# Value products in four quarters of TensorE, in the banks of T, with T's eviction behind them

## The chip, the cores and the metric

The kernel runs on one core of a Trainium2 chip. The metric is the time of one execution on the device, in microseconds (us). The core's engines run their own instruction streams and meet through semaphores: TensorE (PE; its weight loads appear as PEld), VectorE (DVE), ScalarE (ACT), GpSimd (POOL), and SyncE (SP), which here issues DMAs only.

## The reference

There are 16384 samples of 50 tokens with 64 numbers each. Each sample has a domain of eight, with its own query weights and its own layer-norm scale and bias. Per sample there is one attention of two heads, a residual product, a ReLU and a layer norm:

```python
keys = jnp.einsum('bfe,eo->bfo', inputs, W_key)
values = jnp.einsum('bfe,eo->bfo', inputs, W_Value)
querys = jnp.einsum('bfe,beo->bfo', inputs, W_Query_domains[idx])
scores = jnp.einsum('bihd,bjhd->bhij', q, k) / np.sqrt(HD)
attn = jax.nn.softmax(scores, axis=-1)
out = jnp.einsum('bhij,bjhd->bihd', attn, v).reshape(b, f, e)
out = jax.nn.relu(out + jnp.einsum('bfe,eo->bfo', inputs, W_Res))
# mean and variance over the 64 numbers, scale and bias of the domain
```

## The kernel before

Samples are sorted by domain through indices, in groups of ten of one domain. A *chunk* is one group: five pairs of samples, one sample of a pair on partitions 0 to 63 and the other on 64 to 127. An *iteration* (loop index t) handles five chunks, one in each *slot* u = 0 to 4, and a *block* is five iterations (25 chunks of five pairs). There are 66 blocks, so 330 iterations, with some more around them in which only a part of the stages runs.

Everything is a software pipeline written out by hand. Each engine has a function `body(t, on)` with its instructions of one iteration in the order of the slots, and semaphores with counts say what must be done first. On an engine what stands first in its stream is done first. The stages of a chunk, each a slot or more behind the one before:

- T (L831, slot u): the tokens times the matrix that joins query and key weights of the domain. Four products, one for each quarter of TensorE's array (64 rows times 64 columns), into the two banks of `ps_t2`. ACT evicts both banks at once to `t_sb` (L712).
- Scores (L819, one slot later): five products, one per pair, into `ps_s`. They wait for T's eviction, and for VectorE's subtraction of the chunk before, which frees `ps_s`.
- Values (L840, in the same slot as the scores, behind the next chunk's T): ten products of 64 columns into `ps_v`, for each pair one in the upper left and one in the lower right quarter. ACT evicts them in two parts to `vbd` (L723).
- Softmax: VectorE's maximum and subtraction (L605, L610), ACT's exponential (L728); one slot later VectorE's sum and reciprocal (L590, L593) and POOL's product (L397), called normalisation below.
- Transposes of the probabilities (L790, three slots behind T), evicted by ACT (L675); product with the values (L800, four slots behind), on top of the residual product (L857); ACT's ReLU out of `ps_y` (L683).
- Layer norm, an iteration at a time: SP fetches `yst`, PE transposes it back in three lumps in slots 2 to 4 (L849), VectorE centres it (L558, L562), ACT squares it; POOL does a Newton step (L442 to L449, slot 3), and scale and bias (`affine`, L380 and L384, in slots 4 and 0).
- Input: POOL gathers the rows of the iteration (L368, slot 3), ACT reorders them (L692, slot 1), and PE transposes the ten planes in three lumps of 4, 3 and 3 (L776, `x_turn`) into the one bank `ps_xt`, which ACT evicts to `xt` (L655, `x_out`). Lump 0 is at the end of slot 2, lump 1 in slot 3 between scores and T, lump 2 at the end of slot 3; a lump waits for the eviction of the one before. SP then loads `xbd` and `xsw` (the same tokens with the two samples of a pair swapped) from `xt`. At a block's start SP waits for all of the block's x evictions (L305).

In a slot PE's order is: transposes of probabilities, product with the values, wait for what T will need (L809 to L811), scores, T, values, back transposes, residual product. The waits of L809 to L811 are for T's weights and loads and for T's eviction, and stand ahead of the scores, though the scores do not use them.

Of the kernel before, what the change touches and what calls it, by code (L numbers as in the profile page):

```python
# [30 lines left out]
HD = E // H  # L31
# [15 lines left out]
XT_LUMPS = [(0, 4), (4, 3), (7, 3)]  # L47
# [58 lines left out]
def build(nc, x, ids, w_q, w_k, w_v, w_res, ln_scale, ln_bias, out):  # L106
# [12 lines left out]
    with ExitStack() as ctx:  # L119
# [3 lines left out]
        def sem(name):  # L123
            return ctx.enter_context(nc.semaphore(name))

        ps_s, ps_pt, ps_v, ps_y, ps_bk, ps_xt = (
            ctx.enter_context(nc.psum_tensor(n, [P, 512], F32))
            for n in ("ps_s", "ps_pt", "ps_v", "ps_y", "ps_bk", "ps_xt"))
        ps_t2 = ctx.enter_context(nc.psum_tensor("ps_t2", [P, 2, 512], F32))
        ps_t = ps_t2[:, 0, :]  # L130

        a_banks = [(ps_t2[:, 1, :], ps_xt), (ps_y, ps_bk)]
# [4 lines left out]
        wv = sb("wv", [P, E])  # L137
# [113 lines left out]
        def _(sp):  # L251
# [5 lines left out]
            for s in range(2):  # L257
                for r in range(H):
                    h = r ^ s
                    c0 = r * E + s * HD  # L260
                    sp.dma_start(wv[s * E:(s + 1) * E, r * HD:(r + 1) * HD],
                                 w_v[:, h * HD:(h + 1) * HD]).then_inc(S["wvr_in"], 16)
# [30 lines left out]
            def body(t, on):  # L293
                for u in range(U):
# [331 lines left out]
        def _(act):  # L626
# [13 lines left out]
            act.wait_ge(S["wvr_in"], 8 * 16)  # L640
# [4 lines left out]
            def x_out(t, g, on):  # L645

                f0, nf = XT_LUMPS[g]
                act.wait_ge(S["xt_mm"], t * 3 + g + 1)
                if "lag" in on and g == 0:
# [3 lines left out]
                    for b in range(len(X_LOADS)):  # L653
                        act.wait_ge(xb_in[b], (t - 5) * 64)
                nc.scalar.activation(  # L655
                    xt[:, bass.ds(t // ITS % 2 * NP, NP), bass.ds(t % ITS * FI + f0, nf)],
                    ps_xt[:, 0:nf * NP].rearrange("p (f q) -> p q f", f=nf), ACT.Copy).then_inc(S["xt_ev"], 1)
# [11 lines left out]
            def body(t, on):  # L669
                for u in range(U):  # L670
# [17 lines left out]
                    if "xt" in on and u == 1:  # L688

                        act.wait_ge(S["x_in"], (t + 1) * 32)  # L690
                        ge(act, S["xt_mm"], t * 3)
# [14 lines left out]
                    if "xt" in on and u == 4:  # L706
                        x_out(t, 2, on)
                    if "front" in on:
                        c, b = chunk(t, u), BUF3[u]
                        act.wait_ge(S["t_mm"], c + 1)  # L710
                        ge(act, S["s_mm"], c - AGO3[u] + 1)
                        nc.scalar.activation(t_sb[:, b, :, :, :],  # L712
                                             ps_t2[:, :, 0:HW_].rearrange("p r (q i) -> p q r i", q=PC),
                                             ACT.Copy).then_inc(S["t_ev"], 1)
                    if "xt" in on and u == 3:
                        x_out(t, 1, on)
                    if lagged(on, u, 1):
# [3 lines left out]
                        for s in range(2):  # L721
                            r = slice(s * E, s * E + F)
                            last = nc.scalar.activation(  # L723
                                vbd[r, b, :, :, s, :],
                                ps_v[r, 0:PC * E].rearrange("p (q h d) -> p q h d", q=PC, h=H), ACT.Copy)
# [3 lines left out]
                                             ).then_inc(S["e_exp"], 1)  # L729

# [4 lines left out]
        def _(pe):  # L735
# [35 lines left out]
            def x_turn(t, g):  # L771

                f0, nf = XT_LUMPS[g]
                ge(pe, S["xt_ev"], t * 3 + g)
# [115 lines left out]
```

## Time and profile before

| | |
|---|---|
| three runs, median (lowest to highest) | 8059.48 us (8056.24 to 8061.28) |
| profiled execution: its time, its span | 8058.88 us, 8057.1 us |
| PE busy | 7541.8 us (94%) |
| DVE, ACT, POOL busy | 6243.0, 6194.4, 5754.3 us (77%, 77%, 71%) |
| mean granted clock of TensorE | 0.980 of full speed |

Busy time is the time in which an engine has an instruction in work; overlapping records count once. PE's records overlap, so a PE that is busy is not yet a PE at its peak, and its share alone does not say that it sets the end. A product of float32 numbers shows as two records. The time of the execution is longer than its span by what lies ahead of the first and behind the last instruction.

### The profile page before, as it was taken

The numbers are of one execution on the slowest core, as the hardware profiler recorded it, in microseconds if no ns is written. First come the engines' busy times: TensorE is split into PE (matmuls) and PEld (weight loads), VectorE is DVE, ScalarE is ACT, GpSimd is POOL, SyncE is SP. The second block draws the span as 40 slices with busy tenths as digits, with TensorE's granted clock in tenths as the row PEclk, the third lists the DMA queues.
The fourth block names the chain that finished last, engine by engine and source line by source line (L and its number), as shares of the span: only waits on it lengthen the run. The fifth ranks groups of instructions, "written<-read, shape, count | busy, mean of one in ns | idle before, by whom it ended". The sixth has DMA issues, their size and how long they took to land.

```text
span 8057.1 us, 332122 instructions
## 1 busy us (share of the span) xinstructions
PE 7541.8 (94%) x114183; PEld 6336.5 (79%) x114183; DVE 6243.0 (77%) x10883; ACT 6194.4 (77%) x12559; POOL 5754.3 (71%) x6421
## 2 busy tenths in 40 slices
PE   5999999999999999999999999999999999999995
PEld 4888788788888888888888888888888888888884
DVE  5677777777777777777777777777777777777776
ACT  2787777777777777777777777777777777777774
POOL 1477777777777777777777777777777777777777
PEclk8999999999999999999999999999999999999997
DMA  2455555555555555555555555555555555555553
GB/s 49 123 152 150 147 148 151 149 148 153 148 151 150 149 147 149 154 147 148 151 152 147 152 148 151 146 153 148 150 151 149 148 150 150 151 145 154 150 139 97
DMA packets 2028855, 1166.77 MB, mean 145 GB/s; under 512 B 1607056, under 2 KB 1945112, under 8 KB 2028819
## 3 DMA queue, kind: packets, MB, share of 16 engines
q1 hardware_dynamic: 1921107, 742.45, 36.7%
q0 software_dynamic: 107712, 423.86, 16.6%
q8 instruction: 20, 0.33, 0.0%
q14 instruction: 16, 0.13, 0.0%
HBM read 220.91 MB, written 216.28 MB: 54 GB/s over the span
## 4 chain that ended last, share of the span: by engine, by line
POOL 43%; issue 40%; DVE 8%; PE 5%; POOLq 2%; DMA 1%; ACT 1%; SPq 0%; DVEq 0%; ACTq 0%
POOL n_sb L380 12%; POOL o_sb L384 12%; DVE n_sb L579 6%; POOL e_sb L397 5%; POOL out_y L409 5%; POOL xin L368 4%; POOL nw L442 1%; PE ps_s L819 1%; POOL rstd L449 1%; POOL nw L444 1%; PE ps_y L800 1%; POOL gb_sb L429 1%; PE ps_t L831 1%; POOL x_idx L361 1%; PE ps_v L840 1%
## 5 line engine op out<-in xcount | busy, mean ns | idle before, releaser
L397 POOL TENSOR_TENSOR e_sb<-e_sb,sm 100x500 f32<-100x500 f32 x1650 | 1906.1, 1155 | 1409.5 <-DVE sm L593 1393.2
L819 PE MATMUL ps_s<-xbd,t_sb 128*100 128x100 f32 x16500 | 1856.9, 260 | 185.4 <-DMA xsw<-xt 131.0
L819 PEld LDWEIGHTS ps_s<-xbd,t_sb 128*100 128x100 f32 x16500 | 1586.9, 168 | 291.6 <-issue 216.4
L712 ACT ACTIVATE t_sb<-ps_t 128x500 f32<-128x500 f32 x1650 | 964.3, 584 | 897.5 <-PE ps_t L831 897.5
L605 DVE TENSOR_REDUCE mx<-ps_s 100x10 f32<-100x500 f32 x1650 | 1110.6, 673 | 494.5 <-PE ps_s L819 473.2
L723 ACT ACTIVATE vbd<-ps_v 50x320 f32<-50x320 f32 x3300 | 1418.4, 430 | 38.7 <-PE ps_v L840 19.2
L590 DVE TENSOR_REDUCE sm<-e_sb 100x10 f32<-100x500 f32 x1650 | 1104.9, 670 | 391.0 <-ACT e_sb L728 351.2
L840 PEld LDWEIGHTS ps_v<-wv,xbd 64*50 64x50 f32 x33000 | 1183.1, 124 | 241.1 <-issue 12.4
L800 PE MATMUL ps_y<-pt_sb,vbd 114*64 114x50 f32 x33000 | 1306.5, 226 | 0.0
L800 PEld LDWEIGHTS ps_y<-pt_sb,vbd 114*64 114x64 f32 x33000 | 1097.7, 138 | 211.8 <-issue 3.7
L728 ACT ACTIVATE e_sb<-e_sb 100x500 f32<-100x500 f32 x1650 | 1027.4, 623 | 262.8 <-DVE e_sb L610 228.9
L840 PE MATMUL ps_v<-wv,xbd 64*50 64x64 f32 x33000 | 1219.4, 218 | 0.0
L380 POOL TENSOR_TENSOR n_sb<-n_sb,gb_sb 125x640 f32<-125x640 f32 x660 | 1018.9, 1544 | 255.6 <-DVE n_sb L579 252.8
L610 DVE TENSOR_TENSOR e_sb<-ps_s,mx 100x500 f32<-100x500 f32 x1650 | 1119.7, 679 | 56.6
L831 PE MATMUL ps_t<-xbd,a_sb 64*64 64x250 f32 x6600 | 1071.5, 402 | 5.8 <-DMA xsw<-xt 5.8
L384 POOL TENSOR_TENSOR o_sb<-n_sb,gb_sb 125x640 f32<-125x640 f32 x660 | 1022.0, 1548 | 73.2
L831 PE MATMUL ps_t<-xsw,a_sb 64*64 64x250 f32 x6600 | 1072.0, 402 | 0.0
L675 ACT ACTIVATE pt_sb<-ps_pt 114x500 f32<-114x500 f32 x1650 | 968.7, 587 | 133.1 <-PE ps_pt L790 97.3
L857 PE MATMUL ps_y<-xt,wres 128*128 (+1 forms) x3300 | 1055.3, 402 | 0.6 <-ACT yt L683 0.6
L790 PE MATMUL ps_pt<-ident,e_sb 100*114 100x100 f32 x8250 | 1001.9, 252 | 34.7 <-POOL e_sb L397 3.4
L790 PEld LDWEIGHTS ps_pt<-ident,e_sb 100*114 100x114 f32 x8250 | 839.3, 135 | 219.2 <-POOL e_sb L397 142.9
L558 DVE TENSOR_REDUCE lsum<-ps_bk 125x6 f32<-125x384 f32 (+1 forms) x990 | 595.6, 602 | 489.6 <-PE ps_bk L849 486.4
(109 smaller groups left out, 9956.1 us busy)
## 6 DMA issues: line engine op xcount, KB each, us to landing
yst<-yt SPq DMA_DIRECT2D x330, 625.0 KB
xbd<-xt SPq DMA_DIRECT2D x1320, 125.0 KB
xsw<-xt SPq DMA_DIRECT2D x1320, 125.0 KB
a_sb<-a_tab SPq DMA_DIRECT2D x1650, 64.0 KB, 3.7
xbd<-xt SPq DMA_DIRECT2D x660, 62.5 KB
xsw<-xt SPq DMA_DIRECT2D x660, 62.5 KB
xin<-in_x,x_idx POOLq DMA_INDIRECT x660, 4.0
out_y<-o_sb,o_idx POOLq DMA_INDIRECT x660
```

The costliest lines, as they stand in the source:

```text
L380: nc.gpsimd.tensor_tensor(nv, nv, gam, ALU.mult).then_inc(S["gam_done"], 1)
L384: nc.gpsimd.tensor_tensor(ov, nv, bet, ALU.add).then_inc(S["o_done"], 1)
L397: nc.gpsimd.tensor_tensor(v, v, r, ALU.mult).then_inc(S["e_norm"], 1)
L590: nc.vector.tensor_reduce(out=sm[0:TOK, b, :], in_=e_sb[0:TOK, b, :, 0:F], axis=AX_X, op=ALU.add).then_inc(S["sum_done"], 1)
L605: nc.vector.tensor_reduce(out=mx[0:TOK, b, :], in_=sv, axis=AX_X, op=ALU.max).then_inc(S["max_done"], 1)
L610: nc.vector.tensor_tensor(e_sb[0:TOK, b, :, 0:F], sv, m, ALU.subtract).then_inc(S["sub_done"], 1)
L723: last = nc.scalar.activation(vbd[r, b, :, :, s, :], ps_v[r, 0:PC * E].rearrange("p (q h d) -> p q h d", q=PC, h=H), ACT.Copy)
L790: last = nc.tensor.transpose(ps_pt[0:ROWS, q * TOK:(q + 1) * TOK], e[:, q * 2 * E:q * 2 * E + ROWS], ident[0:TOK, 0:TOK])
L800: last = nc.tensor.matmul(ps_y[h * E:(h + 1) * E, q * F:(q + 1) * F], vbd[0:ROWS, b, q, h, :, :].rearrange("p s d -> p (s d)"), pt_sb[0:RO ...
L819: last = nc.tensor.matmul(ps_s[0:TOK, q * TOK:(q + 1) * TOK], t_sb[:, BUF3[b], q, :, :].rearrange("p r i -> p (r i)"), xbd[:, b, q, :, :]. ...
L831: last = nc.tensor.matmul(ps_t2[e * E:(e + 1) * E, r, 0:HW_], a_sb[k, u, r ^ e, :], xs, start=True, stop=True)
L840: last = nc.tensor.matmul(ps_v[s * E:s * E + F, q * E:(q + 1) * E], xbd[k, b, q, s, :], wv[k, :], start=True, stop=True)
```

## The change

The bank of `ps_v` is given up. The values go to T's banks: `ps_t2` has four banks, of which the first two hold T in columns 0 to 249 and 640 to 889 and the values in columns 320 to 639, three pairs in the first bank and two in the second; the last two banks hold the x transposes, four planes in a bank. The ten value products use all four quarters: for pairs 0, 1 and 2 both samples are multiplied on the upper rows, for pairs 3 and 4 on the lower, one of the two taken from `xsw`. `wv` holds the weights twice for that, with four more loads ahead of the loop. As T and the values share banks, ACT evicts T only when the values of the slot are done (`v_mm`), and then evicts the values and takes the exponential. On PE the conditions of T and the eviction of the last values are waited for ahead of the fifth score product, not of the first. The x transposes are two lumps of five; the second stands behind the values of slot 3, and its eviction behind the exponential of slot 3.

```diff
-XT_LUMPS = [(0, 4), (4, 3), (7, 3)]
+XT_LUMPS = [(0, 5), (5, 5)]
+V_PAIRS = [(0, 1, 2), (3, 4)]
+V0, T1 = 512 - 3 * E, 512 + 2 * E
...
+        ps_tv = ps_t2[:, :, :].rearrange("p a c -> p (a c)")
+        ps_xt = ps_t2[:, 2:4, :]
+        ps_v = ps_tv[:, V0:T1].rearrange("p (q e) -> p q e", e=E)
...
-                        sp.wait_ge(S["xt_ev"], t // ITS * (ITS * 3))
+                        sp.wait_ge(S["xt_ev"], t // ITS * (ITS * 2))
...
-                    if "xt" in on and u == 4:
-                        x_out(t, 2, on)
                     if "front" in on:
                         c, b = chunk(t, u), BUF3[u]
                         act.wait_ge(S["t_mm"], c + 1)
+                        ge(act, S["v_mm"], c)
                         ge(act, S["s_mm"], c - AGO3[u] + 1)
...
-                    if "xt" in on and u == 3:
-                        x_out(t, 1, on)
...
                         nc.scalar.activation(e_sb[0:TOK, b, :, 0:F], e_sb[0:TOK, b, :, 0:F], ACT.Exp
                                              ).then_inc(S["e_exp"], 1)
+                    if "xt" in on and u == 3:
+                        x_out(t, 1, on)
...
+            def t_ready(t, u):
+
+                pe.wait_ge(a_in[u], (t - 4) * 16)
+                pe.wait_ge(xb_in[X_LOAD_OF[u]], (t - 4) * 64)
+                ge(pe, S["t_ev"], chunk(t, u))
...
                         for q in range(PC):
+                            if q == PC - 1:
+                                ge(pe, S["v_ev"], c)
+                                if "front" in on:
+                                    t_ready(t, u)
                             last = nc.tensor.matmul(
                                 ps_s[0:TOK, q * TOK:(q + 1) * TOK],
...
-                        for q in range(PC):
-                            for s in range(2):
-                                k = slice(s * E, (s + 1) * E)
-                                last = nc.tensor.matmul(ps_v[s * E:s * E + F, q * E:(q + 1) * E],
-                                                        xbd[k, b, q, s, :], wv[k, :], start=True, stop=True)
+                        for i in range(3):
+                            for r in range(2):
+                                for e in range(2):
+                                    if i < len(V_PAIRS[r]):
+                                        q, k = V_PAIRS[r][i], slice(r * E, (r + 1) * E)
+                                        xs = xbd[k, b, q, e, :] if r == e else xsw[k, b, q, :]
+                                        last = nc.tensor.matmul(ps_v[e * E:e * E + F, q, :], xs, wv[k, e, :],
+                                                                start=True, stop=True)
                         last.then_inc(S["v_mm"], 1)
+                    if "xt" in on and u == 3:
+                        x_turn(t, 1)
```

PE in slot 3, from the scores on, before (`ps_s` scores, `ps_xt` an x lump, `ps_t` T, `ps_v` values, `ps_bk` back transposes, `ps_y` residual product):

```order
L819 MATMUL ps_s<-xbd,t_sb 100x100 x4
L103 REGISTER_ALU
L776 MATMUL ps_xt<-ident,xint 128x125 [waits xt_ev]
L776 MATMUL ps_xt<-ident,xint 128x125 x2
L831 MATMUL ps_t<-xbd,a_sb 64x250 x2
L831 MATMUL ps_t<-xsw,a_sb 64x250 x2
L840 MATMUL ps_v<-wv,xbd 50x64 x10
L103 REGISTER_ALU
L849 MATMUL ps_bk<-perm_id,yst 125x128 [waits c_done]
L849 MATMUL ps_bk<-perm_id,yst 125x128 x2
L857 ISA [waits xt_ev,y_ev]
L857 MATMUL ps_y<-xt,wres 128x250
```

And in the changed kernel, where the values are written under the name `ps_t` from `wv`, and the x lump under `ps_t` from `xint`:

```order
L832 MATMUL ps_s<-xbd,t_sb 100x100 x3
L832 MATMUL ps_s<-xbd,t_sb 100x100 [waits xb_in1,t_ev,a_in3,v_ev]
L842 MATMUL ps_t<-xbd,a_sb 64x250 x2
L842 MATMUL ps_t<-xsw,a_sb 64x250 x2
L854 MATMUL ps_t<-wv,xbd 50x64
L854 MATMUL ps_t<-wv,xsw 50x64 x2
L854 MATMUL ps_t<-wv,xbd 50x64 x2
L854 MATMUL ps_t<-wv,xsw 50x64 x2
L854 MATMUL ps_t<-wv,xbd 50x64 x2
L854 MATMUL ps_t<-wv,xsw 50x64
L105 REGISTER_ALU
L784 MATMUL ps_t<-ident,xint 128x125 [waits xt_ev]
```

The x lump of three that stood between scores and T is gone from there, a lump of five stands behind the values and ahead of the back transposes, and the waits for T's loads and weights and for the evictions of T and of the values stand at the fifth score product.

ACT from the eviction of the first x lump in slot 3 on, before (`t_sb` T's eviction, `vbd` the values', `e_sb` the exponential, `pt_sb` that of the transposes, `yt` the ReLU):

```order
L655 ACTIVATE xt<-ps_xt 128x125x4
L710 REGISTER_ALU
L712 ACTIVATE t_sb<-ps_t 128x500 [waits s_mm,t_mm]
L648 REGISTER_ALU
L655 ISA [waits xt_mm]
L655 ACTIVATE xt<-ps_xt 128x125x3
L723 ACTIVATE vbd<-ps_v 50x10x32 [waits av_mm,v_mm]
L723 ACTIVATE vbd<-ps_v 50x10x32
L728 ACTIVATE e_sb<-e_sb 100x10x50 [waits sub_done]
L675 ACTIVATE pt_sb<-ps_pt 114x500 [waits av_mm,pt_mm]
L682 ISA [waits av_mm]
L683 ISA [waits y_in]
```

And in the changed kernel:

```order
L664 ACTIVATE xt<-ps_t 128x125x5
L717 REGISTER_ALU
L720 ACTIVATE t_sb<-ps_t 128x500 [waits s_mm,v_mm,t_mm]
L730 ACTIVATE vbd<-ps_t 50x10x32 [waits av_mm,v_mm]
L730 ACTIVATE vbd<-ps_t 50x10x32
L734 ACTIVATE e_sb<-e_sb 100x10x50 [waits sub_done]
L656 REGISTER_ALU
L664 ISA [waits xt_mm]
L664 ACTIVATE xt<-ps_t 128x125x5
L684 ACTIVATE pt_sb<-ps_pt 114x500 [waits av_mm,pt_mm]
L691 ISA [waits av_mm]
```

T's eviction waits for the values too (`v_mm`), the x eviction that followed it stands behind the exponential, and the values' eviction follows T's at once.

## Rows read from the trace of the kernel before

**Rows 1.** The page: the chain that ended last by engine; a group of instructions

```profile
POOL 43%; issue 40%; DVE 8%; PE 5%; POOLq 2%; DMA 1%; ACT 1%; SPq 0%; DVEq 0%; ACTq 0%
...
L840 PE MATMUL ps_v<-wv,xbd 64*50 64x64 f32 x33000 | 1219.4, 218 | 0.0
```

**Rows 2.** Timeline of POOL; columns: start us, length us, line, operation, count, [idle before]

```profile
4011.89 1.01 POOL L397 TENSOR_TENSOR e_sb<-e_sb,sm 100x500 f32<-100x500 f32 x1
...
4019.30 1.02 POOL L397 TENSOR_TENSOR e_sb<-e_sb,sm 100x500 f32<-100x500 f32 x1 [2.68 <-DVE sm L593]
...
4023.84 0.23 POOL L449 TENSOR_TENSOR rstd<-rs,nw 125x20 f32<-125x20 f32 x1
4025.14 1.69 POOL L397 TENSOR_TENSOR e_sb<-e_sb,sm 100x500 f32<-100x500 f32 x1 [1.08 <-DVE sm L593]
...
4035.04 1.02 POOL L397 TENSOR_TENSOR e_sb<-e_sb,sm 100x500 f32<-100x500 f32 x1
```

**Rows 3.** Timeline of PE, slots 2 and 3 of the same iteration

```profile
4012.96 0.64 PE L790 MATMUL ps_pt<-ident,e_sb 100*114 100x100 f32 x5
...
4014.25 1.13 PE L819 MATMUL ps_s<-xbd,t_sb 128*100 128x100 f32 x10
4015.31 0.43 PE L831 MATMUL ps_t<-xbd,a_sb 64*64 64x250 f32 x2
...
4015.78 0.72 PE L840 MATMUL ps_v<-wv,xbd 64*50 64x64 f32 x20
...
4018.96 1.12 PE L819 MATMUL ps_s<-xbd,t_sb 128*100 128x100 f32 x10
4020.51 0.54 PE L776 MATMUL ps_xt<-ident,xint 125*128 125x125 f32 x3 [0.42 <-ACT xt L655]
...
4021.45 0.72 PE L840 MATMUL ps_v<-wv,xbd 64*50 64x64 f32 x20
```

**Rows 4.** Timeline of ACT, same stretch

```profile
4016.03 0.59 ACT L712 ACTIVATE t_sb<-ps_t 128x500 f32<-128x500 f32 x1 [0.36 <-PE ps_t L831]
...
4017.45 0.62 ACT L728 ACTIVATE e_sb<-e_sb 100x500 f32<-100x500 f32 x1
...
4019.84 0.61 ACT L655 ACTIVATE xt<-ps_xt 128x500 f32 x1 [0.22 <-DMA xsw<-xt]
4021.70 0.59 ACT L712 ACTIVATE t_sb<-ps_t 128x500 f32<-128x500 f32 x1 [1.24 <-PE ps_t L831]
4022.18 0.56 ACT L655 ACTIVATE xt<-ps_xt 128x375 f32 x1
...
4023.49 0.62 ACT L728 ACTIVATE e_sb<-e_sb 100x500 f32<-100x500 f32 x1
```

**Rows 5.** Timeline of DVE, same stretch

```profile
4017.83 0.56 DVE L562 SCALAR_TENSOR_TENSOR c_sb<-ps_bk,lsum 125x384 f32 x1 [0.21 <-DVE lsum L558]
4018.31 0.66 DVE L590 TENSOR_REDUCE sm<-e_sb 100x10 f32<-100x500 f32 x1
...
4023.45 0.56 DVE L562 SCALAR_TENSOR_TENSOR c_sb<-ps_bk,lsum 125x384 f32 x1 [0.16 <-DVE lsum L558]
4024.14 0.67 DVE L590 TENSOR_REDUCE sm<-e_sb 100x10 f32<-100x500 f32 x1
```

**Rows 6.** L442, 2000 to 6000 us; count, min/median/max ns, first and last start

```profile
L442 POOL TENSOR_TENSOR nw<-lhalf,rs x169: 236/237/249, 2009.8 to 5987.2; 125x20 f32<-125x20 f32 x169
```

**Rows 7.** Timeline of ACT at a block's end

```profile
4048.36 0.56 ACT L655 ACTIVATE xt<-ps_xt 128x375 f32 x1
```

**Rows 8.** Timeline of PE at the next block's start

```profile
4054.05 1.10 PE L819 MATMUL ps_s<-xbd,t_sb 128*100 128x100 f32 x10 [1.90 <-DMA xsw<-xt]
...
4055.55 1.28 PE L840 MATMUL ps_v<-wv,xbd 64*50 64x64 f32 x20
```

**Rows 9.** Windows: stretch, us, busy PE, PEld, DVE, ACT, POOL, granted clock, ...

```profile
4012.96:4036.11 23.15, 22.40 (x345) 18.86 (x345) 18.57 (x33) 18.67 (x40) 17.18 (x19) 1.00 0.56 151
4055.50:4058.70 3.20, 3.20 (x34) 2.50 (x25) 1.33 (x3) 2.07 (x4) 2.63 (x3) 0.51 0.61 139
```

More of the change, by code:

```diff
@@ L260, in _ @@
                     c0 = r * E + s * HD
-                    sp.dma_start(wv[s * E:(s + 1) * E, r * HD:(r + 1) * HD],
-                                 w_v[:, h * HD:(h + 1) * HD]).then_inc(S["wvr_in"], 16)
+                    for k in range(2):
+                        sp.dma_start(wv[k * E:(k + 1) * E, s, r * HD:(r + 1) * HD],
+                                     w_v[:, h * HD:(h + 1) * HD]).then_inc(S["wvr_in"], 16)
                     sp.dma_start(wres[s * E:(s + 1) * E, c0:c0 + HD],
@@ L654, in x_out @@
                         act.wait_ge(xb_in[b], (t - 5) * 64)
+                xv = ps_xt[:, :, :].rearrange("p a (f q) -> p q (a f)", f=4)
                 nc.scalar.activation(
                     xt[:, bass.ds(t // ITS % 2 * NP, NP), bass.ds(t % ITS * FI + f0, nf)],
-                    ps_xt[:, 0:nf * NP].rearrange("p (f q) -> p q f", f=nf), ACT.Copy).then_inc(S["xt_ev"], 1)
+                    xv[:, 0:NP, 0:nf], ACT.Copy).then_inc(S["xt_ev"], 1)
             def square(k, s):
@@ L723, in body @@
                             last = nc.scalar.activation(
-                                vbd[r, b, :, :, s, :],
-                                ps_v[r, 0:PC * E].rearrange("p (q h d) -> p q h d", q=PC, h=H), ACT.Copy)
+                                vbd[r, b, :, :, s, :], ps_v[r, :, :].rearrange("p q (h d) -> p q h d", h=H), ACT.Copy)
                         last.then_inc(S["v_ev"], 1)
@@ L773, in x_turn @@
                 f0, nf = XT_LUMPS[g]
-                ge(pe, S["xt_ev"], t * 3 + g)
+                ge(pe, S["xt_ev"], t * 2 + g)
                 for f in range(nf):
-                    last = nc.tensor.transpose(ps_xt[:, f * NP:(f + 1) * NP],
+                    last = nc.tensor.transpose(ps_xt[:, f // 4, f % 4 * P:f % 4 * P + NP],
                                                xint[0:NP, f0 + f, :, :].rearrange("p s e -> p (s e)"),
@@ L805, in body @@
                         last.then_inc(S["av_mm"], 1)
-                    if "front" in on:
-                        c = chunk(t, u)
-                        pe.wait_ge(a_in[u], (t - 4) * 16)
-                        pe.wait_ge(xb_in[X_LOAD_OF[u]], (t - 4) * 64)
-                        ge(pe, S["t_ev"], c)
+                    if "front" in on and not lagged(on, u, 1):
+                        t_ready(t, u)
                     if lagged(on, u, 1):
                         c, b = chunk(t, u, 1), (u - 1) % U
-                        ge(pe, S["v_ev"], c)
                         pe.wait_ge(S["t_ev"], c + 1)
@@ L823, in body @@
                         last.then_inc(S["s_mm"], 1)
-                    if "xt" in on and u == 3:
-                        x_turn(t, 1)
                     if "front" in on:
@@ L830, in body @@
                             xs = xbd[k, u, :, e, :] if r == e else xsw[k, u, :, :]
[L831 removed]
+                            last = nc.tensor.matmul(ps_tv[e * E:(e + 1) * E, r * T1:r * T1 + HW_], a_sb[k, u, r ^ e, :], xs,
                                                     start=True, stop=True)
@@ L861, in body @@
                         x_turn(t, 0)
-                    if "xt" in on and u == 3:
-                        x_turn(t, 2)
             over(pe, {"first": (0, 1), "seventh": (6, 7), "xt": XT, "xt_on": (0, NI + 1), "front": FRONT, "lag": LAG,
```

23 lines of the change are left out of this document (12 added, 11 removed).

## The prediction

> **What bounds the kernel now.** I read the chain of waits first: POOL holds 43% of it and PE only 5%, although PE is the engine with the most busy time [rows 1]. So the end is set by a loop that passes through POOL. The timelines show where. POOL's normalisation of slot 1 (L397) starts at 4011.89 and again at 4035.04, so an ordinary iteration takes 23.15 us [rows 2]. In between POOL waits for VectorE twice, 2.68 us before the normalisation of slot 3 (4019.30) and 1.08 us before that of slot 4 (4025.14). From 4025.14 to the end of slot 1's at 4036.06 it hardly waits, and PE's transposes of slot 2 (L790) start 0.06 us behind that end, as at 4012.96 [rows 2, 3]. I call that start zero and count on from it.
>
> Two branches lead from zero to slot 4's normalisation. Branch A: the scores of slot 2 (14.25), T (15.31), the values (15.78); on ACT T's eviction (16.03) and the exponential (17.45); on VectorE the sum (18.31); on POOL slot 3's normalisation at +6.34, the gathers and the Newton step, which end at 24.07 (+11.11). Branch B: PE goes on to the scores of slot 3 (18.96, +6.00), an x lump that waits 0.42 us for ACT (20.51), the values (21.45, +8.49); on ACT T's eviction (21.70), an x eviction (22.18), two of values, the exponential (23.49); the sum (24.14); normalisation at 25.14, that is +12.18 [rows 2 to 5]. B is the later by 1.07 us. 12.18 to there, 10.97 from there to the next zero: 23.15.
>
> Every fifth iteration is longer. L442 runs 169 times from 2009.8 to 5987.2, so the mean period is 3977.4/168 = 23.675 us, 0.525 more, or 2.6 us per block [rows 6]. At a block's start the scores wait 1.90 us for the x loads, though only T, behind them, and the next slot's work use what is loaded; the last x eviction that the loads wait for begins at 4048.36 [rows 7, 8]. Behind that wait the granted clock is 0.51 for 3.2 us, against 1.00 in an ordinary iteration [rows 9]: about 1.2 GHz of 2.4, and the values take 1.28 instead of 0.72 us.
>
> **The change part by part.**
>
> *Values in four quarters.* Ten products go in five rounds of two now, and in three rounds after (4, 4, 2). A round has two records; 20 records take 0.72 us, one lasts 0.218 [rows 1, 3], so half-rounds follow each other at (0.72 - 0.218)/9 = 0.056. Six of them end after 5 x 0.056 + 0.218 = 0.50: 0.22 less per slot. T's four products have eight records of 250 columns; two of them alone span 0.43, and all eight are through 0.47 us after T's start, when the values begin, so four quarters do work beside one another there [rows 3]. No row shows it for 64 columns: the bounds are 0.50 and, with no two products beside each other, 19 x 0.056 + 0.218 = 1.28. I take 0.50, by the nearest row, T's.
>
> *T's eviction behind the values.* It may start when the values end. In slot 2 that is 2.82 + 0.50 + 0.06 (the step from an engine to the next, as 4012.90 to 4012.96) = 3.38, where it began at 3.07. The exponential stands 1.42 behind it (16.03 to 17.45), at 4.80, and ends at 5.42. The sum, which stood behind the centring (17.83 + 0.56), now follows the exponential at 5.45; normalisation 0.99 later at 6.44, 0.10 later than now. From there to the Newton step's end is 4.77 (19.30 to 24.07): branch A gives 11.21. Queued behind the waiting eviction are ACT's values, exponential, and the next slot's work, all of it later by as much.
>
> *The x lumps, five and five.* One leaves the place between scores and T in slot 3: scores to T is 1.06 again (14.25 to 15.31), not 2.02. The first lump grows by one transpose; five take 0.64 with about 0.07 overlapped [rows 3], so 0.57, one 0.11. PE's values of slot 3 then start at 8.49 - 0.22 + 0.11 - 0.96 = 7.42. T's eviction begins at 7.98, and with no x eviction between it and the values' the exponential at 9.40 (now 1.79 behind it, then 1.42), ending at 10.02. But the second lump now stands ahead of the back transposes, so the centring ends not 2.56 behind the values' start (24.01 - 21.45) but 2.56 - 0.22 + 0.57 = 2.91: 10.33. The sum follows at 10.33 and the normalisation 1.00 later: branch B gives 11.33. ACT issues one x eviction fewer, of five planes instead of four or three; the first hides in the 1.24 us that ACT waits before T [rows 4]. Behind the second, which now follows the exponential, wait the eviction of slot 4's transposes and of its y; PE asks for these a slot later. At most 0.2 us of either I let into the range.
>
> *Waits at the last score product.* The evicted values and T's loads are now asked for between the fourth and the fifth product. Were they late, the fifth would stand with T, the values and all of PE behind it, and VectorE's maximum would wait; in an ordinary iteration they are there over 1 us before, since ACT's three evictions end 1.5 us behind the values and the fifth product comes 2.6 us behind them. If the wait instructions left a hole between products, its bounds are 0 and the 0.22 that ACT's own row of several waits shows at 4019.84 [rows 4], twice on branch B: 0.44. I take 0, since the queue issues ahead while four products of 0.2 us run.
>
> *Block starts.* The second x eviction ends at about 10.02 + 0.7 = 10.7, where the last one now ends at 4048.92, 12.81 behind its zero (4036.11). Scores waited from 4052.1 to 4054.05; all of it is earlier by 2.1 us, and T asks 0.8 later. I take the wait, with its slow clock, as gone: 0.525 per iteration; the other bound is that all of it stays, 317 x 0.525 = 166 us, which ends at 7790. The four added loads before the loop cost a few us at most, and I count none.
>
> *Sum.* The later branch gives 11.33 + 10.97 = 22.30. PE's own work, 22.40 busy less five times 0.22 = 21.3, fits inside; so do ACT's 18.7 and VectorE's 18.6 [rows 9]. 317 iterations have all stages on: 317 x 23.675 = 7505 of the profiled 8058.9 (span 8057.1 and 1.8 around it; the median is 8059.5), the other 554 I leave. 317 x 22.30 + 554 = 7623, about 7625.
>
> **Rivals.**
> 1. *What PE gains, the evictions take.* The values' 0.22 is worth nothing, or the waits among the scores leave holes: 0.44 on branch B, period 22.74, 7763 us. For it: T's eviction now waits for all of the values, and the exponential with it. Against it: ACT idles 0.36 to 1.24 us there now. The Trainium skill (TensorEngine Tiling, PSUM Bottleneck) says that tiling speeds TensorE but not the emptying of PSUM, which may become the limit; by that rule this would be the case.
> 2. *POOL lets go and PE becomes the bound*: 317 x 21.3 + 554 = 7306. Against it: both branches need over 11.2 us, and POOL's 10.97 behind them is its own work.
> 3. *Slower: TensorE's clock falls in every iteration.* PE would idle about 1 us per period (22.3 - 21.3), much of it just before zero, where now it idles 0.75 (23.15 - 22.40) in the whole iteration. A fall costs 3.2 x 0.49 = 1.6 on the path from zero to slot 3's scores: period 23.9, 317 x 23.9 + 554 = 8130. It decides if it comes in nine iterations of ten (1.375/1.6 = 0.86). For it: it fell behind 1.90 us of waiting [rows 8, 9]. Against: the 0.42 of slot 3 goes unpunished. The Trainium skill (TensorE: Matmul & The Clock Gate, The HAM clock gate) calls the throttled clock the default, which activity lifts; the 0.51 behind the idle stretch agrees.
> 4. *The quarters do not run beside each other*: values of 1.28, once on PE's way and once ahead of T's eviction, 2 x 0.78 later: 23.86, 8118 us.
>
> **How the numbers follow.** Forecast, 7540 to 7700: 0.60. Rival 1, to 7800: 0.16. Rival 2 and anything under 7540: 0.10. Rival 3: 0.05; rival 4: 0.03. A remainder of 0.06 between 7800 and 8075, half of it no change. A measurement of this kernel tells 0.2%, 16 us, from none. Faster 0.87, same 0.04, slower 0.09. Range 7490 to 7790.
>
> **What would show it.** Values 0.50 long in the PE timeline; no x wait in slot 3; T's eviction waiting for the values; period near 22.3 and alike in all five iterations of a block; POOL's wait ahead of slot 4 shrunk to a few tenths; PE idle 0.5 to 1 us before slot 2's transposes; granted clock 1.00 throughout. A value phase over 0.6, a granted clock under 0.95 in ordinary iterations, or a 1 us wait of POOL that stays would prove me wrong.

## The result and the profile after

The changed kernel takes 7793.45 us in the median of four runs (7787.35 to 7812.0), the kernel before in the same session 8060.38. The ratio is 0.9674, 95% interval 0.9657 to 0.969: 267 us faster, where 7625 us, or 435 less, was forecast. The result lies just above the range. The profiled execution took 7787.4 us, its span is 7785.5 and its mean granted clock 0.983.

First the page, the lines that answer to [rows 1]: the chain by engine, then groups of instructions (busy us, mean ns of one | idle us before them, releaser).

```profile
issue 35%; POOL 28%; DVE 17%; PE 14%; DVEq 3%; ACT 2%; POOLq 1%; DMA 1%; ACTq 0%; SPq 0%
...
L405 POOL TENSOR_TENSOR e_sb<-e_sb,sm 100x500 f32<-100x500 f32 x1650 | 1717.7, 1041 | 1062.7 <-DVE sm L601 1033.6
...
L388 POOL TENSOR_TENSOR n_sb<-n_sb,gb_sb 125x640 f32<-125x640 f32 x660 | 1018.0, 1542 | 505.3 <-DVE n_sb L587 502.3
...
L587 DVE TENSOR_TENSOR n_sb<-c_sb,rstd 125x640 f32<-125x640 f32 x660 | 963.2, 1460 | 214.7 <-POOL rstd L457 133.0
```

POOL still leads among the engines, but VectorE's share of the chain has doubled, and a wait stands out that the forecast does not have: POOL idles 502.3 us in all in front of its scale (L388), for VectorE's scaled product (L587). The kernel before had half of it:

```profile
L380 POOL TENSOR_TENSOR n_sb<-n_sb,gb_sb 125x640 f32<-125x640 f32 x660 | 1018.9, 1544 | 255.6 <-DVE n_sb L579 252.8
```

The scale runs twice an iteration, once for each half of the layer norm. Of the 255.6 us, 234.4 stood in slot 0 and 21.2 in slot 4; of the 505.3 now, 228.1 stand in slot 0 and 277.2 in slot 4.

Second, the mean period from POOL's first Newton instruction, to be read as [rows 6]:

```profile
L450 POOL TENSOR_TENSOR nw<-lhalf,rs x175: 236/238/252, 2004.3 to 5988.3; 125x20 f32<-125x20 f32 x175
```

It is 3984.0/174 = 22.897 us, where it was 23.675 and 22.30 was forecast.

Third, an ordinary iteration with its zero at 3777.63 and the next at 3800.31, 22.68 later. PE and ACT in slot 3 (start us, length us), which answer to [rows 3] and [rows 4]:

```profile
3784.58 0.43 PE L842 MATMUL ps_t<-xbd,a_sb 64*64 64x250 f32 x2
...
3785.05 0.22 PE L854 MATMUL ps_t<-wv,xbd 64*50 64x64 f32 x2
...
3785.35 0.22 PE L854 MATMUL ps_t<-wv,xsw 64*50 64x64 f32 x1
3785.49 0.76 PE L784 MATMUL ps_t<-ident,xint 125*128 125x125 f32 x5
```

```profile
3785.65 0.59 ACT L720 ACTIVATE t_sb<-ps_t 128x500 f32<-128x500 f32 x1 [0.48 <-PE ps_t L854]
3786.14 0.86 ACT L730 ACTIVATE vbd<-ps_t 50x320 f32<-50x320 f32 x2
3787.02 0.62 ACT L734 ACTIVATE e_sb<-e_sb 100x500 f32<-100x500 f32 x1
3787.67 0.77 ACT L664 ACTIVATE xt<-ps_t 128x625 f32 x1
```

The values last 0.52, from 3785.05 to 3785.57; T's eviction waits for them; the second x lump and its eviction stand where the diff put them, and no PE row of the slot waits.

POOL and VectorE in the same iteration, to be read against [rows 2] and [rows 5]:

```profile
3784.08 1.03 POOL L405 TENSOR_TENSOR e_sb<-e_sb,sm 100x500 f32<-100x500 f32 x1 [2.72 <-DVE sm L601]
...
3788.61 0.23 POOL L457 TENSOR_TENSOR rstd<-rs,nw 125x20 f32<-125x20 f32 x1
3788.80 1.03 POOL L405 TENSOR_TENSOR e_sb<-e_sb,sm 100x500 f32<-100x500 f32 x1
3790.72 1.55 POOL L388 TENSOR_TENSOR n_sb<-n_sb,gb_sb 125x640 f32<-125x640 f32 x1 [0.90 <-DVE n_sb L587]
...
3794.20 1.02 POOL L405 TENSOR_TENSOR e_sb<-e_sb,sm 100x500 f32<-100x500 f32 x1 [0.23 <-DVE sm L601]
3795.98 1.54 POOL L388 TENSOR_TENSOR n_sb<-n_sb,gb_sb 125x640 f32<-125x640 f32 x1 [0.76 <-DVE n_sb L587]
```

```profile
3788.50 0.22 DVE L601 RECIPROCAL sm<-sm 100x10 f32<-100x10 f32 x1
3789.14 1.37 DVE L587 TENSOR_TENSOR n_sb<-c_sb,rstd 125x640 f32<-125x640 f32 x1 [0.42 <-POOL rstd L457]
3790.43 0.67 DVE L613 TENSOR_REDUCE mx<-ps_s 100x10 f32<-100x500 f32 x1
```

Slot 4's normalisation is at 3788.80 (+11.17), earlier than forecast, and POOL does not wait ahead of it. But it now begins before VectorE's scaled product. VectorE has its reciprocal done at 3788.72 and then waits for POOL's Newton step, which ends at 3788.84; 0.30 later the scaled product begins, lasts 1.37, and POOL, done with the normalisation at 3789.83, has nothing to do for 0.90. VectorE's maximum and all behind it are later too, so that POOL waits again before slot 0's normalisation. Before the change the same normalisation at 4025.14 lasted 1.69 [rows 2]: VectorE was first there, with 0.83 for the scaled product, and POOL went on to its scale without a wait. VectorE there, and then POOL's second scale, in slot 0, which did wait:

```profile
4025.12 0.83 DVE L579 TENSOR_TENSOR n_sb<-c_sb,rstd 125x640 f32<-125x640 f32 x1
```

```profile
4031.78 1.54 POOL L380 TENSOR_TENSOR n_sb<-n_sb,gb_sb 125x640 f32<-125x640 f32 x1 [0.76 <-DVE n_sb L579]
```

The changed kernel has both orders. In 12 of its 260 middle iterations VectorE is first, as in the one with its zero at 3913.83. POOL there, then VectorE:

```profile
3924.80 0.23 POOL L457 TENSOR_TENSOR rstd<-rs,nw 125x20 f32<-125x20 f32 x1
3925.36 1.69 POOL L405 TENSOR_TENSOR e_sb<-e_sb,sm 100x500 f32<-100x500 f32 x1 [0.33 <-DVE sm L601]
3927.01 1.55 POOL L388 TENSOR_TENSOR n_sb<-n_sb,gb_sb 125x640 f32<-125x640 f32 x1
...
3930.22 1.60 POOL L405 TENSOR_TENSOR e_sb<-e_sb,sm 100x500 f32<-100x500 f32 x1
...
3935.04 1.01 POOL L405 TENSOR_TENSOR e_sb<-e_sb,sm 100x500 f32<-100x500 f32 x1
```

```profile
3925.07 0.22 DVE L601 RECIPROCAL sm<-sm 100x10 f32<-100x10 f32 x1
3925.34 0.82 DVE L587 TENSOR_TENSOR n_sb<-c_sb,rstd 125x640 f32<-125x640 f32 x1
```

The reciprocal came at 3925.29, behind the Newton step (3925.03); the scaled product started at once, the normalisation 0.02 behind it lasts 1.69, and the next zero comes at 3936.11. Though slot 4's normalisation starts 0.36 later within the iteration, the period is 22.28 instead of 22.68: from that start to the next zero it takes 10.75 with VectorE first and 11.51 with POOL first. That is the theory to test: **the order of these two products** is worth some 0.75 us an iteration, and the change turned it round, because it made the two branches end within 0.12 us of each other.

The 0.75 holds two meetings. In slot 0 a normalisation of POOL meets the scaled product of the other half, and there POOL was first already in the kernel before, with the 0.76 of waiting at 4031.78. In the changed kernel POOL is first at both meetings in 248 of the 260 middle iterations, and VectorE at both in the 12. From slot 4's normalisation to slot 0's it takes 5.39 (median) with POOL first in slot 4 and 4.85 with VectorE first, and from there to the next zero 6.11 and 5.91. So the meeting in slot 4, which the change turned round, is worth some 0.55, and the one in slot 0 some 0.20. Where VectorE is first in slot 4, its next scaled product begins 4.93 behind the first in the kernel before (4025.12 to 4030.05) and comes, in the median, 0.07 behind POOL's normalisation of slot 0; in the changed kernel it begins 4.64 behind (3925.34 to 3929.98) and comes 0.23 ahead.

### The profile page after: what moved, and what is told of

It reads as the page before. It is cut to its first block, busy times and chain, and to the rows that moved or that the text cites. A ratio compares the mean times of both kernels' runs of the same rounds, so it can differ in the third digit from the quotient of the medians.

```text
span 7785.5 us, 330820 instructions
## 1 busy us (share of the span) xinstructions
PE 7149.8 (92%) x114183; PEld 5946.7 (76%) x114183; DVE 6366.7 (82%) x10883; ACT 6055.4 (78%) x12229; POOL 5580.3 (72%) x6421
## 4 chain that ended last, share of the span: by engine, by line
issue 35%; POOL 28%; DVE 17%; PE 14%; DVEq 3%; ACT 2%; POOLq 1%; DMA 1%; ACTq 0%; SPq 0%
POOL n_sb L388 7%; POOL o_sb L392 7%; DVE n_sb L587 6%; POOL out_y L417 4%; DVE sm L598 4%; PE ps_s L832 3%; POOL xin L376 3%; POOL e_sb L405 3%; DVE mx L613 3%; DVE lsum L566 3%; PE ps_y L814 2%; PE ps_t L842 2%; PE ps_t L784 2%; PE ps_pt L804 2%; PE ps_t L854 1%
## 5 line engine op out<-in xcount | busy, mean ns | idle before, releaser
L405 POOL TENSOR_TENSOR e_sb<-e_sb,sm 100x500 f32<-100x500 f32 x1650 | 1717.7, 1041 | 1062.7 <-DVE sm L601 1033.6
L832 PE MATMUL ps_s<-xbd,t_sb 128*100 128x100 f32 x16500 | 1882.2, 261 | 241.6 <-DVE e_sb L618 212.7
L730 ACT ACTIVATE vbd<-ps_t 50x320 f32<-50x320 f32 x3300 | 1405.5, 426 | 19.5
L388 POOL TENSOR_TENSOR n_sb<-n_sb,gb_sb 125x640 f32<-125x640 f32 x660 | 1018.0, 1542 | 505.3 <-DVE n_sb L587 502.3
L804 PEld LDWEIGHTS ps_pt<-ident,e_sb 100*114 100x114 f32 x8250 | 812.7, 135 | 541.7 <-POOL e_sb L405 454.6
L587 DVE TENSOR_TENSOR n_sb<-c_sb,rstd 125x640 f32<-125x640 f32 x660 | 963.2, 1460 | 214.7 <-POOL rstd L457 133.0
L854 PEld LDWEIGHTS ps_t<-wv,xbd 64*50 64x50 f32 x16500 | 788.4, 123 | 216.8 <-issue 9.5
L854 PE MATMUL ps_t<-wv,xsw 64*50 64x64 f32 x16500 | 825.6, 217 | 0.0
```

The lines of the kernel that those rows point to most:

```text
L388: nc.gpsimd.tensor_tensor(nv, nv, gam, ALU.mult).then_inc(S["gam_done"], 1)
L405: nc.gpsimd.tensor_tensor(v, v, r, ALU.mult).then_inc(S["e_norm"], 1)
L587: nc.vector.tensor_tensor(n_sb[0:NP, s, :, :], c, r, ALU.mult).then_inc(S["n_done"], 1)
L730: last = nc.scalar.activation(vbd[r, b, :, :, s, :], ps_v[r, :, :].rearrange("p q (h d) -> p q h d", h=H), ACT.Copy)
L804: last = nc.tensor.transpose(ps_pt[0:ROWS, q * TOK:(q + 1) * TOK], e[:, q * 2 * E:q * 2 * E + ROWS], ident[0:TOK, 0:TOK])
L832: last = nc.tensor.matmul(ps_s[0:TOK, q * TOK:(q + 1) * TOK], t_sb[:, BUF3[b], q, :, :].rearrange("p r i -> p (r i)"), xbd[:, b, q, :, :]. ...
```

## The experiments

Each is an edit of the changed kernel unless another is named, and its time stands beside that of the kernel before on the same chip (8061 to 8066 us).

**The Newton step a slot earlier.** POOL's four instructions stand in slot 2, ahead of the x gathers; then only the reciprocal is late, and VectorE, which makes it, is first.

```diff
-                    if u == 3 and "x" in on:
-                        gather_x(t + 1)
-                    if u == 3 and "ln" in on:
+                    if u == 2 and "ln" in on:
...
+                    if u == 3 and "x" in on:
+                        gather_x(t + 1)
```

> The changed kernel with POOL's Newton step moved from behind the gathers in slot 3 to the end of slot 2, where POOL waits 2.7 us. Theory L: rstd is ready long before slot 4, VectorE's scaled product follows its reciprocal at once and is first, as in the kernel before; slot 4's normalisation keeps its start near +11.15, and from there to the next zero it takes 10.7 to 10.9 instead of 11.5: period 22.0, 7560 to 7610 us. Rival W: branch B ends at +11.1 by VectorE's reciprocal as it does now, the Newton step was not what was waited for, no change, 7780 to 7800 us.

Measured: 7551.37 us (7546.27 to 7556.75), ratio 0.9368 (0.9352 to 0.9383), the best kernel of this study. POOL, then VectorE, in an iteration with its zero at 2074.19:

```profile
2080.15 0.23 POOL L455 TENSOR_TENSOR rstd<-rs,nw 125x20 f32<-125x20 f32 x1
...
2085.36 1.68 POOL L405 TENSOR_TENSOR e_sb<-e_sb,sm 100x500 f32<-100x500 f32 x1 [1.17 <-DVE sm L601]
2087.01 1.54 POOL L388 TENSOR_TENSOR n_sb<-n_sb,gb_sb 125x640 f32<-125x640 f32 x1
```

```profile
2085.34 0.82 DVE L587 TENSOR_TENSOR n_sb<-c_sb,rstd 125x640 f32<-125x640 f32 x1
```

Slot 4's normalisation begins at +11.17 as in the changed kernel, but the scaled product stands before it, and the period is 21.91. VectorE is first in slot 0 too, where the change alone had POOL first. All idle time before L388, over both slots, fell from 505.3 us to 13.4:

```profile
L388 POOL TENSOR_TENSOR n_sb<-n_sb,gb_sb 125x640 f32<-125x640 f32 x660 | 1019.8, 1545 | 13.4 <-DVE n_sb L587 10.4
```

**The same move in the kernel before.** There the reciprocal came last anyway, so the order in slot 4 should not turn.

```diff
-                    if u == 3 and "x" in on:
-                        gather_x(t + 1)
-                    if u == 3 and "ln" in on:
+                    if u == 2 and "ln" in on:
...
+                    if u == 3 and "x" in on:
+                        gather_x(t + 1)
```

> The kernel before with the Newton step alone moved to slot 2. There the scaled product goes first already, and branch B ends later than the Newton step. Theory L: ordinary iterations unchanged at 23.15, some 0 to 40 us from the iterations in which a gather is issued late: 8020 to 8065. If an earlier Newton step is worth 0.7 us per iteration in itself, whatever goes first: 7840.

Measured: 8066.31 us, ratio 1.0 (0.9991 to 1.001). VectorE is first in slot 4 in all 260 middle iterations, and in slot 0 POOL is first in 252 of them, as without the move. So the move is worth 242 us behind the change and nothing ahead of it; it is not a gain of its own that was added to the change's.

**Two rounds of the values done twice**, which writes the same numbers again and makes the phase 0.73 long, where it was 0.72 before the change.

```diff
-                        for i in range(3):
+                        for i in (0, 1, 0, 1, 2):
```

> The changed kernel with the first two rounds of value products done twice (same results written twice), five rounds instead of three: the values take 0.72 us as in the kernel before. It prices the shorter values. If they lie twice on branch B and once on branch A as the prediction had it: slot 4's normalisation 0.3 to 0.44 later, period 23.0 to 23.1, 7890 to 7930 us. If PE's work is hidden (PE waits 1 us per period anyway): 7785 to 7800. By theory L there is a third way: a later normalisation lets the scaled product go first in more iterations, which gives back up to 0.37 of it, 7790 to 7850.

Measured: 7789.18 us (7788.57 to 7790.14), ratio 0.9658 (0.9641 to 0.9674): the 0.22 per slot that the change saves costs nothing when it is given back. The main reason is in POOL's rows of an iteration with its zero at 2001.36:

```profile
2013.15 1.69 POOL L405 TENSOR_TENSOR e_sb<-e_sb,sm 100x500 f32<-100x500 f32 x1 [0.36 <-DVE sm L601]
2014.80 1.54 POOL L388 TENSOR_TENSOR n_sb<-n_sb,gb_sb 125x640 f32<-125x640 f32 x1
```

The normalisation comes at +11.79, 0.6 later, but VectorE is first, as in 180 of the 260 middle iterations, nearly all with a period of 22.5 to 22.7. In the other 80 POOL is first, and most take 23.2. A loss on branch B and a gain by the order cancel. The clock, which falls 23 times in the changed kernel's loop (below), does not fall here at all, which is part of the gain.

**Both together**, the Newton step in slot 2 and the doubled rounds: here the order stays the same, so the values' price is seen alone.

```diff
-                    if u == 3 and "x" in on:
-                        gather_x(t + 1)
-                    if u == 3 and "ln" in on:
+                    if u == 2 and "ln" in on:
...
+                    if u == 3 and "x" in on:
+                        gather_x(t + 1)
...
-                        for i in range(3):
+                        for i in (0, 1, 0, 1, 2):
```

> The kernel with the Newton step in slot 2 (7551 us) and the value products in five rounds (first two rounds done twice), 0.72 instead of 0.51 us. Here the scaled product goes first in any case, so the price of the values' length stands alone: by branch B twice 0.22 and the next zero 0.4 later, period 22.35 to 22.4, 7670 to 7700 us. If PE's value time is off the path: 7545 to 7570.

Measured: 7744.83 us (7741.3 to 7751.8), ratio 0.9605 (0.9589 to 0.9621): 193 us more than with three rounds. That is 0.61 us an iteration, more than I expected. POOL in an iteration with its zero at 2074.66:

```profile
2086.41 1.68 POOL L405 TENSOR_TENSOR e_sb<-e_sb,sm 100x500 f32<-100x500 f32 x1 [1.50 <-DVE sm L601]
```

In the most common kind slot 4's normalisation moves from +11.17 to +11.73, so 0.22 of values weighs 0.56 there: it lies on PE's way in slots 2 and 3 (0.44). The other 0.12 comes behind PE: T's eviction in slot 3 begins 0.32 behind the end of the values (+8.69 and +8.37), and 0.09 behind it with three rounds (+8.02 and +7.93). Why it begins so late I don't know.

**Three copies of 128 x 2 numbers** on POOL ahead of slot 4's normalisation, to hold it back.

```diff
...
+                        if u == 4 and "ln" in on:
+                            for d in range(3):
+                                nc.gpsimd.tensor_copy(pad[:, 2 * d:2 * d + 2], idx_tab[:, 0:2])
                         pool.wait_ge(S["rc_done"], c + 1)
```

> The changed kernel with three small copies (128x2, some 0.18 us each) on POOL between the Newton step and slot 4's normalisation; nothing is left out. Theory L (which of two goes first): in the changed kernel slot 4's normalisation on POOL begins at +11.16, 0.34 us ahead of VectorE's scaled product (L587, +11.50), and the second of the two has to stand until the first is through; in the 12 iterations in which the scaled product was first the period was 22.3 instead of 22.67. With the copies the normalisation cannot begin before about +11.6, the scaled product is first, and a POOL with more work gives a shorter period: 22.3 to 22.4, 7670 to 7710 us. Rival W (the shortfall lies with PE, which waits for VectorE and POOL in slot 1 and loses its clock there; POOL's time simply adds up): 0.4 us later per iteration, 7850 to 7920 us.

Measured: 7852.61 us (7844 to 7856), ratio 0.9743 (0.9726 to 0.9759): slower than the changed kernel, and missed; by its time alone rival W of the expectation would have won. The copies took 0.42 together, which puts the two starts 0.03 apart. In 90 of the 260 middle iterations VectorE was first, with a median period of 22.28; in 170 POOL, most with 23.0 to 23.1, or with 24.0 to 24.1 where the clock fell. It fell 74 times in the loop, where it fell 23 times in the changed kernel. The median start of the normalisation is the same in both kinds, +11.54 and +11.53, and from there to the next zero it takes 10.74 with VectorE first and 11.50 with POOL first. POOL in one of the latter, then VectorE:

```profile
2054.66 0.42 POOL L405 COPY pad<-idx_tab 128x2 int32<-128x2 int32 x3
2055.04 1.02 POOL L409 TENSOR_TENSOR e_sb<-e_sb,sm 100x500 f32<-100x500 f32 x1
2056.97 1.54 POOL L389 TENSOR_TENSOR n_sb<-n_sb,gb_sb 125x640 f32<-125x640 f32 x1 [0.91 <-DVE n_sb L591]
```

```profile
2055.01 1.73 DVE L591 TENSOR_TENSOR n_sb<-c_sb,rstd 125x640 f32<-125x640 f32 x1 [0.21 <-issue]
```

The scaled product is listed 0.03 ahead and still lost: at that distance the starts in the records do not say who wins, the lengths do (1.02 beside 1.73). So it is the two kinds of iteration side by side in one run that speak for the order, and not the time; rival W's falls of the clock came as well, and nearly all of them in iterations with POOL first.

**The same held back by semaphores**: POOL waits for the end of its own Newton step and raises a semaphore eight times first.

```diff
...
+                        if u == 4 and "ln" in on:
+                            pool.wait_ge(S["rstd_done"], t - 11)
+                            for d in range(8):
+                                pool.sem_inc(S["pad"], 1)
```

> The changed kernel with POOL's own queue held, with no work on POOL, between the Newton step and slot 4's normalisation: it waits for its Newton step and then counts a semaphore up eight times. Nothing is left out. With the copies the two started 0.03 us apart and either went first, 22.3 us the one way and 23.0 the other in the same run. Theory L: held back by 0.3 us or more with POOL idle, the normalisation comes after the scaled product, which is then first in nearly every iteration: period 22.3 to 22.5, 7670 to 7730 us, although nothing but a delay was added. Rival W, or if going first is not what decides: 0.2 to 0.5 later per iteration, 7850 to 7950 us.

Measured: 7765.34 us (7746.44 to 7770.92), ratio 0.963 (0.9614 to 0.9646): above what was expected. VectorE is first in every middle iteration. In four of five the period is 22.2 to 22.4, though slot 4's normalisation begins 0.84 later than in the changed kernel, at +12.01. Every fifth takes 23.66. In one of those, POOL:

```profile
3242.41 1.02 POOL L409 TENSOR_TENSOR e_sb<-e_sb,sm 100x500 f32<-100x500 f32 x1 [1.10 <-issue]
...
3248.45 1.02 POOL L409 TENSOR_TENSOR e_sb<-e_sb,sm 100x500 f32<-100x500 f32 x1 [1.81 <-issue]
```

Slot 0's reciprocal had ended at 3246.05, 2.4 us ahead of the product that needs it, and the profile shows nothing that POOL waits for. Without the 1.38 us of every fifth iteration the time would be about 317 x 1.38/5 = 87 lower, 7678. What holds POOL there I don't know; the edit itself may bring it.

**The wait of T's eviction by itself.** In the kernel before, which keeps its separate bank for the values, T's eviction waits for them too.

```diff
                         act.wait_ge(S["t_mm"], c + 1)
+                        ge(act, S["v_mm"], c)
```

> The kernel before with one line of the change alone: ACT's eviction of T also waits for the values of the slot. By the prediction's branch B slot 4's normalisation comes 0.5 us later (T's eviction at +9.27 instead of +8.74), the scaled product still goes first, period 23.65, 160 us more: 8200 to 8240. If ACT's idle time before T hid it: 8060 to 8080.

Measured: 8202.49 us (8200.91 to 8204.86), ratio 1.0175 (1.0158 to 1.0192). An ordinary period is 23.72, against 23.15, with slot 4's normalisation at +12.76 instead of +12.18. ACT's waits in slots 2 and 3 of such an iteration show the price:

```profile
2018.48 0.59 ACT L713 ACTIVATE t_sb<-ps_t 128x500 f32<-128x500 f32 x1 [0.92 <-PE ps_v L841]
...
2024.16 0.59 ACT L713 ACTIVATE t_sb<-ps_t 128x500 f32<-128x500 f32 x1 [1.82 <-PE ps_v L841]
```

So T's eviction behind the values costs 141 us in the kernel before, where the values take 0.72.

**The waits back at the first score product.**

```diff
+                        ge(pe, S["v_ev"], c)
+                        if "front" in on:
+                            t_ready(t, u)
                         for q in range(PC):
-                            if q == PC - 1:
-                                ge(pe, S["v_ev"], c)
-                                if "front" in on:
-                                    t_ready(t, u)
```

> The changed kernel with the waits for T's conditions and the values' eviction back ahead of the first score product. If the moved waits are worth something only at block starts: the scores there wait 0.8 us longer for the x loads, 63 times, plus some falls of the clock, 7810 to 7870 us, ordinary iterations unchanged at 22.67. If the waits between the products cost holes in every slot: faster, by up to 0.44 per iteration, down to 7650.

Measured: 7798.98 us (7796.46 to 7803.45), ratio 0.9671 (0.9655 to 0.9687), within 6 us of the changed kernel, so the expectation missed. PE's wait for the loads did come back, but not the time. The wait in all, its count and the longest, here and then in the changed kernel:

```profile
PE ps_s L831 <- DMA xsw<-xt: 103.9, 84, 2.5
```

```profile
PE ps_s L832 <- DMA xsw<-xt: 27.2, 65, 1.5
```

77 us of waiting cost about 6. The order of the two products did not move (VectorE first in 14 of the middle iterations, in 12 without the edit), but the clock fell 14 times in the loop instead of 23, which by the price found below may hide some 12 us. So some 18 of the 77 reached the end, by this estimate, and most lay off the path that sets it.

**Gathers in slot 2, scale and scaled product in slot 3**, on top of the early Newton step: can POOL's part be shortened further?

```diff
-                    if u == 4 and "ln" in on:
+                    if u == 2 and "x" in on:
+                        gather_x(t + 1)
+                    if u == 3 and "ln" in on:
                         affine(t - 12, 0)
...
-                    if u == 4 and "ln" in on:
+                    if u == 3 and "ln" in on:
                         scaled(k, 0)
```

> As the run with the Newton step in slot 2, with the gathers behind it in slot 2 too, and VectorE's scaled product and POOL's first scale and bias (the pair L388, L392 of the first half) in slot 3 instead of 4. It asks what bounds the kernel when POOL's 3.3 us of scale and bias no longer stand between slot 4's normalisation and the next zero. By theory L and the timelines slot 3's normalisation moves from +6.4 to +7.5, scale and bias end near +11.7, slot 4's normalisation follows, and PE's own work is next: period 21.4 to 21.8, 7350 to 7520 us. If the later normalisations stop PE before slot 4's transposes, or the gathers and the scaled product get in each other's way: 22 to 22.7, 7560 to 7800 us.

Measured: 7613.77 us (7607 to 7623), ratio 0.9442 (0.9426 to 0.9458): slower than the Newton step alone. An ordinary period stays at 21.90, every fifth takes 23.30. POOL is early now and waits for VectorE in slot 0, and at that meeting it is first again in every middle iteration, as before the change:

```profile
2039.62 1.03 POOL L405 TENSOR_TENSOR e_sb<-e_sb,sm 100x500 f32<-100x500 f32 x1 [2.41 <-DVE sm L601]
2041.40 1.54 POOL L388 TENSOR_TENSOR n_sb<-n_sb,gb_sb 125x640 f32<-125x640 f32 x1 [0.76 <-DVE n_sb L587]
```

## Why the prediction was right and where it was wrong

**Right: the way to slot 4's normalisation.** From zero, forecast and median of the common kind: T's eviction in slot 2 +3.38 and +3.42, exponential 4.80 and 4.79, slot 3's normalisation 6.44 and 6.45, end of the Newton step 11.21 and 11.20; on branch B the values of slot 3 at 7.42 and 7.42, T's eviction 7.98 and 8.02, exponential 9.40 and 9.39, centring done 10.33 and 10.25, normalisation 11.33 and 11.16. The values take 0.51 for the 0.50 forecast, the wait for the x eviction in slot 3 is gone, the fifth product's waits leave no hole, and PE is busy for 21.30 in the iteration shown, as 21.3 was forecast:

```profile
3777.63:3800.31 22.68, 21.30 (x345) 17.89 (x345) 18.98 (x33) 18.41 (x39) 16.53 (x19) 1.00 0.44 123
3981.44:4005.40 23.96, 22.66 (x345) 19.00 (x346) 20.36 (x34) 18.53 (x39) 17.52 (x20) 0.93 0.55 150
4001.00:4005.40 4.40, 4.02 (x40) 3.21 (x41) 3.64 (x7) 3.28 (x6) 4.16 (x5) 0.61 0.39 91
```

(Windows, to be read as [rows 9]; the last two belong to the clock, below.) Of the signs named, three failed: the period, the granted clock of 1.00 throughout, and PE's idle time, of which only 0.33 us of the 1.38 stand before slot 2's transposes in this iteration.

**Wrong: "10.97 from there to the next zero".** It was carried over from before as POOL's own work, on which POOL "hardly waits". But the trace of before has a wait of 0.76 in it (4031.78), and the term held a condition: that the scaled product starts ahead of slot 4's normalisation, as it did, while POOL was first in slot 0. The stretch measured 11.51 where POOL is first at both meetings, and 10.75 where VectorE is. The prediction's own numbers had the warning in them: the Newton step, for which the scaled product waits, at 11.21, and slot 4's normalisation at 11.33, 0.12 behind it, where 1.07 had lain between the branches before. POOL goes on from its own Newton step without a gap, while VectorE needs 0.30 from there to its start, so by these numbers POOL was first already. The term 11.33 gave back 0.17, so the ordinary period came to 22.67 instead of 22.30: 317 x 0.37 = 117 us. That it is the order, and not the branches, is shown by the early Newton step (same +11.17, period 21.92 in the most common kind, 242 us less), by the two kinds of iteration with the copies, and by that step's nothing in the kernel before. Of the 242 us, the meeting in slot 4 accounts for some 174 (317 x 0.55) and the one in slot 0, which the forecast had with POOL first, for some 63 (317 x 0.20).

**Too large: the block starts, "the wait, with its slow clock, as gone".** The loads' wait did shrink, from 131.0 us in all to 27.2. But the mean period stays 22.897 - 22.67 = 0.23 above the ordinary one, where 0.525 was to vanish: 72 us. About 29 of them are POOL's gather, issued 2.46 us late once in 25 iterations, of which the period keeps 2.31:

```profile
2528.14 1.07 POOL L376 DMA_INDIRECT xin<-in_x,x_idx  x1 [2.46 <-issue]
```

Another 29 or so are 23 falls of the clock (44 before) at 1.28 us each. Most come behind slot 1's two waits of PE, as here ahead of the stretch from 4001.00, whose granted clock is 0.61, so mostly at 1.2 GHz of 2.4:

```profile
3999.31 0.64 PE L804 MATMUL ps_pt<-ident,e_sb 100*114 100x100 f32 x5 [0.59 <-POOL e_sb L405]
...
4001.38 1.61 PE L832 MATMUL ps_s<-xbd,t_sb 128*100 128x100 f32 x10 [0.71 <-DVE e_sb L618]
```

This is rival 3's mechanism, in 23 iterations and not in nine of ten. In 67 of the 260 middle iterations slot 4's normalisation comes at +11.37 with a period of 22.87, some 16 us more, which is about the rest. The 554 us outside the loop came to 529, 25 less, which no step of the forecast had and which hides as much of the error. Together 117 + 72 - 25 = 164, the distance of 7787 from 7623.

**The rivals.** Rival 1 names a time near the measured one (7763), but its mechanism did not come: the evictions took what the prediction gave them and the exponential came on time. That a wait for the values can cost as much is to be seen in the kernel before, where it alone costs 141 us. Rival 2 fell: POOL and VectorE hold the loop, and PE idles 1.38 of 22.68. Rival 4 fell with the 0.51. None of them had two engines changing their turn.

The Trainium skill (SBUF — State Buffer, SBUF: two separate sides) says that a GpSimd operation that reads SBUF and a VectorE operation with two SBUF inputs take a shared pair of ports as an exclusive lock: whichever starts first has it for the whole instruction, and the other blocks. The trace agrees to within 0.15: the scaled product's 0.83 becomes 1.37 where it starts 0.34 behind a normalisation of 1.03 (1.03 - 0.34 + 0.83 = 1.52 by the rule), and the normalisation's 1.02 becomes 1.69 where it starts 0.02 behind a scaled product (0.82 - 0.02 + 1.02 = 1.82). By that rule the length of 1.69 in [rows 2] says who was first before the change.

**Left open.** Why the normalisation comes 0.21 later in those 67 iterations (T's eviction in slot 3 begins at +8.34 there and not at +8.02, though the values end at +7.93 in both), what decides whether the clock falls there, and what holds POOL in every fifth iteration of the kernel held by semaphores.

## What to carry to other kernels

When a change makes two branches end together, look at which instruction of which engine each of them releases, and whether these two can run beside each other: an instruction in [rows 2] that lasts 1.69 at one place and 1.02 at the others shown is the sign that they can't. Before a stretch is carried over as one engine's own work, look for waits inside it: 0.76 us of the 10.97 was one, and it showed what the other order costs. Price the tail behind such a meeting for both orders, and then place the work so that the cheaper order holds by a margin: here four short POOL instructions, moved a slot ahead, brought 7793 us down to 7551, nearly as much again as the whole change. An experiment that gives time back and costs nothing (the doubled rounds) does not show that the time was off the path; hold the order fixed and do it again.

## What the runs showed of the hardware

- Starts 0.03 us apart go either way between POOL's and VectorE's products (VectorE first in 90 iterations, POOL in 170, with the copies in place), and the order at two such meetings decides about 0.75 us of a 22 us loop.
- From the end of POOL's Newton step to the start of VectorE's product that waits for it: 0.30 us (3788.84 to 3789.14). POOL's own next instruction is listed 0.04 ahead of that end.
- Ten products of 64 columns in three rounds over the four quarters (4, 4 and 2) took 0.51 us; in the kernel before, in five rounds of two, 0.72.
